# Chunk loop reordered to fc, then k and v; chunk 0's r, k and v slabs cast straight into the weight ring, its turn and r mix made amid the rounding

### Which function is being tuned?

```python
xn = _layernorm(x, axis=-1)                        # x: 16 x 4096 x 1024, f32
# attention branch
xx = shift xn by one step
xk = xn * mix_k + xx * (1 - mix_k)                 # the same for xv, xr
k, v, r = xk @ Wk.T, xv @ Wv.T, xr @ Wr.T
s = (sigmoid(r) * wkv(time_decay, time_first, k, v)) @ Wo.T      # wkv: a scan over time
# feed-forward branch; W_fc, W_proj rounded to 8 bits with scale = max|W| / 127
h = gelu(xn @ Wq_fc.T + b_fc + 2 * (xn @ A_fc.T) @ B_fc.T)       # 4096 wide
g = silu(h @ Wq_proj.T + b_proj + 2 * (h @ A_proj.T) @ B_proj.T)
x = x + s * g
```

### Which lines change?

- In each chunk and channel block PE does the four fc slabs, then k and v (before: k, v, fc). ACT's order in the block becomes four Gelus, inverse of the block before, terms. The slabs in the ring are numbered anew.
- Between projection halves, PE turns (transposes) the next chunk's tiles 0 and 1 ahead of `middle2`, and tiles 2 and 3 right after `project(i, 1)`.
- The casts of Wr, Wk and Wv no longer run at the start. For chunk 0, GpSimd's queue casts the r slabs straight into the ring once two of W_proj's 16 pieces are rounded, and the k and v slabs after all are; with each pair it also casts a slab of Wo and one row block each of Wr, Wk, Wv to the scratch tensors, for chunk 1 on.
- SP fetches x tiles 2 and 3 after two of the eight stages of W_fc, not after all.
- The memory is laid out anew, so that amid the rounding of W_proj, ACT can copy chunk 0's turned tiles (after piece 5 is scaled) and DVE can make its r mix, one tile after each of pieces 8 to 15. The k and v mix follow the rounding.

```diff
--- before.py
+++ after.py
@@ -55,16 +55,26 @@
     return NSLAB * i + db
 
 
+def slab_fc(i, fb):
+    return NSLAB * i + 8 + 6 * (fb // 4) + fb % 4
+
+
 def slab_k(i, db):
-    return NSLAB * i + 8 + 6 * db
+    return NSLAB * i + 8 + 6 * db + 4
 
 
 def slab_v(i, db):
-    return NSLAB * i + 8 + 6 * db + 1
-
-
-def slab_fc(i, fb):
-    return NSLAB * i + 8 + 6 * (fb // 4) + 2 + fb % 4
+    return NSLAB * i + 8 + 6 * db + 5
+
+
+def is_cast(n):
+
+    return n < 8 or (n < NSLAB and (n - 8) % 6 >= 4)
+
+
+def landed(n):
+
+    return 16 * sum(1 for m in range(n % RING, n + 1, RING) if is_cast(m) == is_cast(n))
 
 
 def build_nc():
@@ -119,23 +129,24 @@
         mv = sb("mv", [128, 8])
         rs = sb("rs", [128, 4])
         car = sb("car", [128, 24])
+        bfc = sb("bfc", [128, C], BF16)
 
         with nc.sbuf_tensor("stg", [128, 32 * 1024], F32) as staged:
             stg = staged
-        h = sb("h", [128, FB * 512], BF16)
-        wo = sb("wo", [128, CB * 1024], BF16)
+
+        ring = sb("ring", [128, RING * 1024], BF16)
         xn_ct = sb("xn_ct", [128, CB * XW], BF16)
         xr = sb("xr", [128, CB * 512], BF16)
         xk = sb("xk", [128, CB * 512], BF16)
         xv = sb("xv", [128, CB * 512], BF16)
-        ring = sb("ring", [128, RING * 1024], BF16)
+        num = sb("num", [128, 512])
+        den = sb("den", [128, 512])
+        h = sb("h", [128, FB * 512], BF16)
+        wo = sb("wo", [128, CB * 1024], BF16)
         xres = sb("xres", [128, 3 * 512])
         gt = sb("gt", [128, 2 * 512])
         sr = sb("sr", [128, CB * 512], BF16)
         ext = sb("ext", [128, 3 * 513])
-        num = sb("num", [128, 512])
-        den = sb("den", [128, 512])
-        bfc = sb("bfc", [128, C], BF16)
         bpj = sb("bpj", [128, C], BF16)
 
         terms_f = xr[:, :].bitcast(F32)
@@ -180,10 +191,15 @@
         q_stg = [sem(f"q_stg{s}") for s in range(8)]
         q_x = [sem("q_x0"), sem("q_x1")]
         q_sl = [sem(f"q_sl{s}") for s in range(RING)]
+        q_cs = [sem(f"q_cs{s}") for s in range(RING)]
         q_xr = [sem(f"q_xr{s}") for s in range(3)]
         q_y = [sem(f"q_y{s}") for s in range(3)]
 
         N_SMALL = 5
+
+        RING_FREE = 16 + 2
+        XN_FREE = 16 + 4
+        MIX_FREE = 16 + 7
         ALL_STAGED = 32
 
         def bank_a(n):
@@ -219,7 +235,7 @@
                     return bank_a(n)
 
                 def slab(n):
-                    e.wait_ge(q_sl[n % RING], 16 * (n // RING + 1))
+                    e.wait_ge((q_cs if is_cast(n) else q_sl)[n % RING], landed(n))
                     return slot(n)
 
                 def turn(c, tb):
@@ -281,8 +297,6 @@
                         t.then_inc(pe_w, 1)
                     if db == 0:
                         e.wait_ge(a_A, use_mid(i) + 1)
-                        if i == 0:
-                            e.wait_ge(q_B, 16 * 8)
                     for j in range(4):
                         t = e.matmul(bank_a(use_fc(i, 4 * db + j)),
                                      bfc[32 * j:32 * j + 32, db * 128:(db + 1) * 128],
@@ -350,29 +364,27 @@
                              start=True, stop=True).then_inc(pe_small, 1)
                 for tb in range(2, 4):
                     turn(0, tb)
-                e.wait_ge(q_a, 32)
+                e.wait_ge(q_a, 16 * 6)
                 for i in range(NCH):
                     middle(i)
                     receive(i)
                     for db in range(8):
+                        expand(i, db)
                         key_value(i, db)
-                        expand(i, db)
                     ahead = i + 1 < NCH
                     project(i, 0)
                     if ahead:
                         turn(i + 1, 0)
+                        turn(i + 1, 1)
                     middle2(i)
+                    project(i, 1)
                     if ahead:
-                        turn(i + 1, 1)
-                    project(i, 1)
+                        turn(i + 1, 2)
+                        turn(i + 1, 3)
                     project_end(i, 0)
                     project_end(i, 1)
                     output(i, 0)
-                    if ahead:
-                        turn(i + 1, 2)
                     output(i, 1)
-                    if ahead:
-                        turn(i + 1, 3)
                     for g in range(2, 8):
                         project(i, g)
                         project_end(i, g)
@@ -437,6 +449,41 @@
                     e.scalar_tensor_tensor(xr[:, cb * 512:(cb + 1) * 512], d[:, :],
                                            tmr[:, cb:cb + 1], ago, ALU.mult, ALU.add
                                            ).then_inc(v_mr, 1)
+                    e.scalar_tensor_tensor(xk[:, cb * 512:(cb + 1) * 512], d[:, :],
+                                           tmk[:, cb:cb + 1], ago, ALU.mult, ALU.add
+                                           ).then_inc(v_mk, 1)
+                    e.scalar_tensor_tensor(xv[:, cb * 512:(cb + 1) * 512], d[:, :],
+                                           tmv[:, cb:cb + 1], ago, ALU.mult, ALU.add
+                                           ).then_inc(v_mv, 1)
+
+                def mix_receive(cb):
+
+                    o = cb * XW
+                    d = num if cb % 2 == 0 else den
+                    if cb == 0:
+                        e.wait_ge(a_T, 4)
+                        e.wait_ge(v_pv, 1)
+                    if cb >= 2:
+                        e.wait_ge(v_mr, cb - 1)
+                    e.tensor_tensor(d[:, :], xn_ct[:, o + 2:o + 514], xn_ct[:, o + 1:o + 513],
+                                    ALU.subtract).then_inc(v_d0, 1)
+                    e.wait_ge(v_d0, cb + 1)
+                    e.scalar_tensor_tensor(xr[:, cb * 512:(cb + 1) * 512], d[:, :],
+                                           tmr[:, cb:cb + 1], xn_ct[:, o + 1:o + 513],
+                                           ALU.mult, ALU.add).then_inc(v_mr, 1)
+
+                def mix_key_value(cb):
+
+                    o = cb * XW
+                    ago = xn_ct[:, o + 1:o + 513]
+                    d = num if cb % 2 == 0 else den
+                    if cb == 0:
+                        e.wait_ge(v_mr, 8)
+                    if cb >= 2:
+                        e.wait_ge(v_mv, cb - 1)
+                    e.tensor_tensor(d[:, :], xn_ct[:, o + 2:o + 514], ago, ALU.subtract
+                                    ).then_inc(v_d, 1)
+                    e.wait_ge(v_d, cb + 1)
                     e.scalar_tensor_tensor(xk[:, cb * 512:(cb + 1) * 512], d[:, :],
                                            tmk[:, cb:cb + 1], ago, ALU.mult, ALU.add
                                            ).then_inc(v_mk, 1)
@@ -566,10 +613,14 @@
                         e.tensor_scalar(wpj[:, j * 2048:(j + 1) * 2048],
                                         stg[:, j * 2048:(j + 1) * 2048], MAGIC, 127.0,
                                         ALU.subtract, ALU.min).then_inc(v_qd, 1)
+                        if m == 1 and j == 7:
+                            e.wait_ge(v_qd, MIX_FREE)
+                            previous(0)
+                        if m == 1 and j >= 8:
+                            mix_receive(j - 8)
                 e.wait_ge(v_qd, ALL_STAGED)
-                previous(0)
                 for cb in range(CB):
-                    mix(0, cb)
+                    mix_key_value(cb)
                 for i in range(NCH):
                     ahead = i + 1 < NCH
                     if i % 8 == 0:
@@ -620,9 +671,8 @@
 
                 def turned(c, tb):
                     e.wait_ge(pe_T, 4 * c + tb + 1)
-                    if tb == 0:
-                        if c > 0:
-                            e.wait_ge(pe_fc, 8 * c)
+                    if tb == 0 and c > 0:
+                        e.wait_ge(pe_fc, 8 * c)
                         e.wait_ge(v_pv, c + 1)
                     e.copy(xn3[:, :, 2 + tb * 128:2 + (tb + 1) * 128],
                            bank_t(tb).rearrange("p (cb t) -> p cb t", t=128)
@@ -667,9 +717,11 @@
                         e.activation(out=part, in_=part, func=AF.Identity,
                                      scale=scl[:, 3 * m + 1:3 * m + 2], bias=cst[:, 1:2]
                                      ).then_inc(a_q, 1)
+                        if m == 1 and j == 5:
+                            e.wait_ge(v_qd, XN_FREE)
+                            for tb in range(4):
+                                turned(0, tb)
                 e.wait_ge(v_qd, ALL_STAGED)
-                for tb in range(4):
-                    turned(0, tb)
                 for i in range(NCH):
                     ahead = i + 1 < NCH
                     e.wait_ge(pe_mid, i + 1)
@@ -685,11 +737,6 @@
                                      in_=bank_a(use_r(i, db)), func=AF.Sigmoid
                                      ).then_inc(a_A, 1)
                     for db in range(8):
-                        if db > 0:
-                            inverse(i, db - 1)
```

(79 more changed lines are left out.)

### What did one profiled run look like?

How to read it: one execution, slowest core, us unless ns; L and a number is a source line. 1 busy time by engine, 2 the same in 40 slices (tenths; PEclk the granted TensorE clock), 3 DMA queues, 4 the chain that set the end, 5 groups by cost and what they waited for, 6 DMA issues and landing times.

```text
span 3255.5 us, 43001 instructions; the slowest of 8 cores (3247.8 to 3255.5 us)
## 1 busy us (share of the span) xinstructions
PE 2869.1 (88%) x14086; PEld 1279.5 (39%) x14086; DVE 1965.6 (60%) x2783; ACT 1481.9 (46%) x1906; POOL 37.4 (1%) x57
## 2 busy tenths in 40 slices
PE   0000899999999999999999999999999999999999
PEld 0000344444444444444444444444444444444444
DVE  0456765758475665748485665748485665757481
ACT  0034553627163544627272644627272644537271
POOL 1001100000000000000000000000000000000000
PEclk9999999999999999999999999999999999999999
DMA  9583533435152534335251534434251524334241
GB/s 140 178 245 116 159 95 118 124 95 162 62 164 73 149 97 126 117 95 155 69 169 62 155 91 130 116 98 149 75 173 57 154 90 136 111 101 130 85 123 43
DMA packets 191133, 389.64 MB, mean 120 GB/s; under 512 B 21058, under 2 KB 21187, under 8 KB 190532
## 3 DMA queue, kind: packets, MB, share of 16 engines
q1 hardware_dynamic: 188356, 377.71, 38.5%
q0 software_dynamic: 2560, 9.18, 2.2%
HBM read 354.03 MB, written 48.23 MB: 124 GB/s over the span
## 4 chain that ended last, share of the span: by engine, by line
PE 68%; DVE 15%; issue 6%; SPq 5%; ACT 3%; DMA 2%; DVEq 1%; ACTq 0%
PE PA L300 28%; PE PA L279 14%; PE PA L241 7%; PE PV L336 7%; PE PK L241 4%; PE PV L241 4%; SPq L793 4%; DVE ext L465 3%; DVE ext L492 2%; ACT stg L667 1%; DVE pm L540 1%; DVE den L487 1%; DVE xr L475 1%; DVE xr L489 1%; DVE num L505 1%
## 5 line engine op out<-in xcount | busy, mean ns | idle before, releaser
L300 PE MATMUL PA<-wpj,h 128*128 128x512 bf16 x4096 | 936.4, 388 | 53.0 <-ACT h L700 53.0
L279 PE MATMUL PA<-xn_ct,ring 128*128 128x512 bf16 x4096 | 910.0, 379 | 2.3 <-ACT h L700 2.3
L300 PEld LDWEIGHTS PA<-wpj,h 128*128 128x128 bf16 x4096 | 406.0, 100 | 553.7 <-issue 99.6
L279 PEld LDWEIGHTS PA<-xn_ct,ring 128*128 128x128 bf16 x4096 | 398.7, 98 | 493.2 <-issue 7.0
L520 DVE TENSOR_TENSOR gt<-gt,PV 128x512 f32<-128x512 f32 x128 | 88.0, 688 | 624.2 <-PE PV L336 373.6
L655 ACT ACTIVATE gt<-PA,scl 128x512 f32<-128x512 f32 x128 | 86.3, 687 | 754.2 <-PE PA L309 754.0
L700 ACT ACTIVATE h<-PA,vec,scl 128x512 bf16<-128x512 f32 x512 | 356.7, 777 | 1.6
L465 DVE TENSOR_TENSOR_SCAN ext<-vw,ext,PK 128x512 f32<-128x512 f32 x128 | 164.0, 1281 | 202.8 <-PE PK L241 185.7
L241 PE MATMUL PA<-xr,ring 128*128 128x512 bf16 x1024 | 226.4, 382 | 24.4 <-DVE xr L437 24.4
L241 PE MATMUL PK<-xk,ring 128*128 128x512 bf16 x1024 | 243.1, 380 | 0.0
L241 PE MATMUL PV<-xv,ring 128*128 128x512 bf16 x1024 | 241.9, 379 | 0.0
(11 more groups left out here) (84 smaller groups left out, 2456.6 us busy)
## 6 DMA issues: line engine op xcount, KB each, us to landing
ring<-wfc_s SPq DMA_DIRECT2D x512, 256.0 KB, 2.8
xld<-xd SPq DMA_DIRECT2D x64, 512.0 KB, 5.3
ring<-wr_s SPq DMA_DIRECT2D x128, 256.0 KB, 2.9
xres<-xd SPq DMA_DIRECT2D x128, 256.0 KB, 2.7
ring<-wk_s SPq DMA_DIRECT2D x128, 256.0 KB, 2.8
ring<-wv_s SPq DMA_DIRECT2D x128, 256.0 KB, 2.7
y<-xres SPq DMA_DIRECT2D x128, 256.0 KB, 2.0
stg<-w_wfc SPq DMA_DIRECT2D x8, 2048.0 KB, 45.8
```

Of the source, the lines that this page charges most:

```text
L279: t = e.matmul(p, w[:, cb * 128:(cb + 1) * 128], xn_ct[:, o:o + 512], start=(cb == 0), stop=False)
L300: e.matmul(p, h[:, fb * 512 + tb * 128:fb * 512 + (tb + 1) * 128], wpj[:, o:o + 512], start=(fb == 0), stop=False)
```

### How fast was the old version?

| | before |
|---|---|
| time, median of 3 runs | 3258.36 us |
| profiled execution | 3257.08 us, span 3255.5 us |
| PE busy | 2869.1 us (88%) |
| DVE busy | 1965.6 us (60%) |
| ACT busy | 1481.9 us (46%) |
| granted TensorE clock, by core | 0.985 to 0.989 |
| PE waits for ACT h (Gelu) at the projection L300 | 53.0 us in 16 waits |
| PE L300, 4096 matmuls of 128x512 | 388 ns each |
| PE L279 (fc), 4096 matmuls of 128x512 | 379 ns each |
| PE waits for xr before the first r product | 24.4 us |

### Did it help?

Faster: a run takes 4.6% less time than it did.

The changed kernel takes 3105.76 us (median of 4 runs, 3105.53 to 3106.88) against 3258.13 us before (median of 3, 3255.85 to 3258.36); the ratio is 0.9535, 95% interval 0.9516 to 0.9554.

The account below looks back on a forecast made before the run. It took PE's idle prologue to 336 us and one PE wait per chunk as what matters: 3258 - 90 (W_fc) - 25 (r wait) + 45 (chunk 0) - 40 (projection) = 3148 us; predicted 3145 us, range 3090 to 3195.

Parts of the forecast that it names:

- Prologue, W_fc: Prologue: without the casts and with x early, the last W_fc pass ends near 77 us, not 168.4; gain 90 us.
- Prologue's end: Before the first r product: with xr made amid the rounding, its 24.44 us wait goes; gain 25 us.
- the loss of the first r product's wait of 24.44 us for `xr`: Prologue's end: making xr amid the rounding was to remove this wait of PE; gain 25 us.
- Chunk 0: Chunk 0: casts starve PE about 5 us a block, some 40 us, plus about 5 us at k's first slab; 45 lost.
- The price of a cast: Chunk 0: 72 us of software queue for some 32 casts, 2.2 us each; six casts per block take 13 us.
- the bias work ahead of k's first slab: Chunk 0: k's first slab waits about 5 us for the bias work queued ahead of it.
- Each later chunk: Projection of each chunk: k and v placed before it cut PE's Gelu wait and slow matmuls; gain 40 us in all.
- half the wait to stay: Projection: of 6.2 us a chunk, 99 us in 16 chunks, half stays, as ACT's terms precede the Gelus; gain 40 us.
- The slow products behind the wait: Each chunk's projection: the 32 matmuls after the 3.25 us Gelu wait take 9.87 us, not 6.91.
- The way to end slower: Later k makes DVE's and ACT's loop PE's limit: 55 us of stalls, 70 us lost in chunk 0; 3268 us.
- the steady term: All 16 chunks, PE's wait at the projection and the slow matmuls behind it: a gain of 40 us.
- the two other parts of the prologue: Loading, rounding and storing after W_fc's passes unchanged; first r product's wait gone, gain 25 us.

Follow-up runs that it names:

- a short stop: Against the changed kernel, PE waits before each chunk's first projection product for the last fc slab's Gelu, about 1.3 us more idle: 3124.5 us, ratio 0.9595.

### Why was the prediction right, and which terms were off?

The kernel took 3105.8 us after 3258.1; 3145 us had been forecast, in a range of 3090 to 3195. The main cause of the gain: the prologue lost 112 us, 93 of them before the rounding of W_fc, and each of the 15 later chunks lost 5.0 us (75 us), because PE now does k and v while ACT makes the Gelus that free the projection's bank. Chunk 0 gave back 37 us, because the 24 casts to the scratch tensors now run in it and hold up its fc slabs.

1. **Prologue, W_fc: forecast 90 us, measured 93.** The argument was that the casts kept the DMA engines at 85 to 144 GB/s while W_fc loaded, and that x tiles queued behind all of W_fc held back eight magnitude passes of 4.34 us. After the change the last pass ends at 75.3 us instead of 168.4. Both halves were tested alone: x tiles late again moved that end to 108.6 us (the kernel took 3131.5 us), the 24 casts back at the start moved it to 131.5 us (3116.1 us). Each part alone brings only a piece: 60 us with the casts gone from the start, 37 with the x tiles early. From W_fc's last pass to W_proj's, which was forecast unchanged, it took 102.3 us instead of 99.2.

2. **Prologue's end: forecast 25 us, measured 22.** From W_proj's last pass to the first r product it was 68.3 us, and is 46.1. The r mix and the turned tiles made amid the rounding lengthened the stretch from that pass to the last rounded piece by 8 us (36.0 to 44.4 us), but the 32.3 us between the last rounded piece and the first r product shrank to 1.7. So the figure came out near, but not by the step that was forecast, the loss of the first r product's wait of 24.44 us for `xr`. That wait is still 23.44 us long, because PE's work ahead of it moved forward as well; what was gained is 30.6 us behind the rounding less 8.3 us in it, and that these come to nearly 25 is in part luck. No run took this part alone; it is read from the two traces.

3. **Chunk 0: forecast 45 us lost, measured 37.** The price of a cast, 2.2 us of all DMA engines, was taken from the trace before; in chunk 0 after the change the software queue took 66.0% of 146 us for 48 casts, 2.0 us each. The mechanism was as forecast: with 24 of the 48 casts moved back to the start, chunk 0 took 180.1 us instead of 221.8, and PE's 31.7 us of waits for fc slabs were gone. So these 24 casts cost 42 us; without them chunk 0 takes about 4 us less than in the kernel before (184.6 us), and 37 are left. The 10 us beyond the waits are most likely products at the lower clock behind the stops: the granted clock was 0.89 from 224 to 370 us, against 0.98 in the like stretch (275 to 365 us) of the kernel with the casts moved back. That was not measured by itself. The forecast had put 5 us of it on the bias work ahead of k's first slab; no such wait shows: the fc products now come first, and k's first slab was there when PE reached it. The Trainium skill says in "DMA: Bandwidth & Descriptors", section "SWDGE vs HWDGE vs iDMA", that each DMA engine takes turns between the queues fed by software and those fed by hardware. By that, an fc slab pays for casts in flight beside it; the traces fit, with slabs that land after 15.6 us beside 48 casts and after 4.7 us beside 24, though they do not show the turns themselves.

4. **Each later chunk: forecast 40 us in all (for 16 chunks), measured 75 (in 15). This is the term that was mis-sized.** The step that failed was "half the wait to stay". (The wait and the slow products behind it had been put at 99 us in 16 chunks; half of that is 50, and 40 was written down.) It rested on the fear that ACT's terms, which follow DVE's scan of k and now stand before the next Gelus, would come later as k does. Against the end of the fc products they barely do. From there to the start of the Gelus it was 1.7 us before (622.8 to 624.5 us) and is 2.0 us after (721.5 to 723.5 us), while 3.5 us of k and v products were put into that gap. Why is read from the two traces alone. DVE's first scan of a chunk does start later, by 7.4 us in chunk 1, and the eight scans follow it at the old pace (81.0 us from the start of the first to the start of the eighth, before and after). But the last Gelus no longer stand behind the terms of the eighth block; they stand behind those of the seventh. The scan that they depend on starts 3.8 us ahead of the end of the fc products before (the eighth, 619.1 us) and 3.5 us ahead of it after (the seventh, 718.1 us). The forecast counted the later k and not the earlier block. So of 49.2 us of waits in chunks 1 to 15, 5.5 remain at the same place. With the order alone put back to k, v, fc, each chunk took 182.3 us again and the kernel 3185.2 us, and the waits were 49.5 us.

5. **The slow products behind the wait: right in kind, too large in size.** The forecast read from one chunk that the 32 products behind the wait took 9.87 us where 6.91 would do, 3 us a chunk. Over all 16 chunks before the change, the group takes 8.35 to 10.01 us, 9.03 in the mean, against 7.07 us for the same group read the same way behind a short stop: 2.0 us a chunk. So 5.2 us a chunk were there to be had, 0.4 us of wait remain, and 5.0 were gained; the sum closes to 0.2 us. That idleness causes the slow products was shown by putting it back: a wait of 4.3 us before each projection, all else as changed, gave, in the chunk that was read, a clock of 0.70 over the 10 us that follow, groups of 9.22 us in the mean and a kernel of 3195 to 3202 us. TensorE has two levels, 2.4 and 1.2 GHz, so 0.70 is a group that ran partly at the lower one. The Trainium skill, in "TensorE: Matmul & The Clock Gate", Part 1, says so too: idleness throttles the array to half its clock and activity releases it; the trace agrees. Here the price was about 2 us per stop of 3 to 4 us.

6. **The way to end slower** (the later k makes the loop of DVE and ACT the limit, 3 to 4 us of new stalls per chunk) did not happen: the longest single wait for ACT in a steady chunk is 1.5 us.

The forecast's sum was 3148 us, given as 3145, and the terms as measured give 3108: the steady term was 35 us too small a gain, chunk 0's net loss 8 us and W_fc's gain 3 us too pessimistic, and the two other parts of the prologue 3 us each too hopeful.

### What carries over to other kernels?

When an engine stops for a moment at the seam of two stages while another clears its accumulator banks, look in the same iteration for products that do not depend on those banks and place them there; a gap of 3.3 us filled with 3.5 us of work was worth 5.0 us a chunk, because the products behind a stop also ran slowly. Price the wait and what runs behind it together, and over all iterations rather than one. A cast DMA is dear: 2.0 us of all engines for a slab of 256 KB, which at the 300 GB/s of the plain loads is under 1 us. It reads 512 KB of f32 for these 256 KB, so by the bytes read it moves about 260 GB/s (an estimate from these 2 us), not far from the plain loads; that would put most of the price down to the wider source, which no run tested. Put such casts where the DMA engines idle. Here both places were busy, and moving 24 casts from the prologue to chunk 0 still won only 10 of the 51 us that it saved at the start.

### What did the runs show of the hardware that was not expected?

A stop of PE costs in two sizes. Behind stops of 0.9 to 1.8 us the 32 projection products took 7.07 us each time, and in the one group read for it the granted clock was 1.00. Behind stops of 2.20 and 2.75 us they took 8.75 and 8.62 us, and behind the stops of 3.0 to 3.7 us of the kernel before, between 8.35 and 10.01 us, with no order by the length of the stop. The next group of 32 such products took 7.1 us again in the chunks that were looked at. And the two costs add up: with a stop put before each projection, waits 59 us longer and groups 33 us slower make 92 us in chunks 1 to 15, which grew by 94.
